# Rotary embedding of a decoder layer: which engine multiplies by the tables, adds, and takes the rests

**Profiler page.** One profiled execution on the slowest core, in us unless ns is written; L12 is line 12 of the kernel. 1 busy time (PEld: TensorE's weight loads), 2 busy tenths in 40 slices (PEclk: granted clock), 3 DMA queues, 4 the chain that ended last, 5 costly groups with the idle time before them and its releaser, 6 DMA issues.

```text
span 816.2 us, 14413 instructions
## 1 busy us (share of the span) xinstructions
PE 724.2 (89%) x4404; PEld 556.7 (68%) x4405; DVE 527.7 (65%) x1349; ACT 301.9 (37%) x599; POOL 226.9 (28%) x280
## 2 busy tenths in 40 slices
PE   4768989899988999889987756999999999999994
PEld 3635756677665767557754544888888888888883
DVE  3776877677767777676787552465656656656663
ACT  3324554424644346444466512222222222222220
POOL 0503433436235342543332240011111211111111
PEclk9859999999999999999999986899999999999998
DMA  8567443304532143412446310010010110111010
GB/s 242 154 177 210 130 131 78 78 2 130 157 100 53 24 130 87 142 43 63 120 131 216 103 61 17 14 37 25 26 39 26 39 39 26 39 31 33 30 34 3
DMA packets 41333, 65.70 MB, mean 80 GB/s; under 512 B 11207, under 2 KB 13255, under 8 KB 41296
## 3 DMA queue, kind: packets, MB, share of 16 engines
q1 hardware_dynamic: 36768, 56.85, 26.0%
q0 software_dynamic: 2800, 8.43, 2.8%
q10 hardware_dynamic: 1728, 0.01, 0.1%
HBM read 26.43 MB, written 14.46 MB: 50 GB/s over the span
## 4 chain that ended last, share of the span: by engine, by line
PE 77%; DVE 10%; issue 5%; ACT 2%; POOL 2%; DMA 2%; DVEq 0%; POOLq 0%; SPq 0%; ACTq 0%
PE A L451 11%; PE A L452 11%; PE A L453 11%; PE num L556 5%; PE B L521 5%; PE B L670 4%; PE den L556 4%; PE C L543 4%; DVE B L1067 2%; PE num L451 2%; PE num L453 2%; PE num L452 2%; PE C L453 2%; PE C L451 2%; PE C L452 2%
## 5 line engine op out<-in xcount | busy, mean ns | idle before, releaser
L451 PE MATMUL A<-arena 128*128 128x512 f32 (+2 forms) x472 | 178.9, 379 | 6.2 <-DVE arena L1293 2.9
L452 PE MATMUL A<-arena 128*128 128x512 f32 (+2 forms) x472 | 173.9, 368 | 0.0
L453 PE MATMUL A<-arena 128*128 128x512 f32 (+2 forms) x472 | 173.2, 367 | 0.0
L1067 DVE CUSTOM_DVE_ANT_0 B<-B,cst 128x128 f32<-128x128 f32 (+3 forms) x256 | 122.1, 509 | 52.6 <-PE B L521 50.4
L451 PEld LDWEIGHTS A<-arena 128*128 128x128 f32 x472 | 91.2, 193 | 25.8 <-issue 7.9
L1293 DVE TENSOR_TENSOR arena<-B,arena 128x512 fp32r<-128x512 f32 x77 | 53.0, 688 | 80.1 <-ACT arena L874 80.1
L788 ACT ACTIVATE probsA<-C 128x512 f32<-128x512 f32 (+1 forms) x128 | 62.2, 492 | 109.9 <-PE C L543 109.8
L521 PE MATMUL B<-arena 96*128 96x256 f32 (+2 forms) x256 | 80.3, 360 | 24.0 <-DVE mx L1067 21.8
L453 PEld LDWEIGHTS A<-arena 128*128 128x128 f32 x472 | 91.0, 193 | 14.8
L452 PEld LDWEIGHTS A<-arena 128*128 128x128 f32 x472 | 91.3, 193 | 11.9
L925 POOL TENSOR_TENSOR rope<-rope,cst 128x512 f32<-128x512 f32 x64 | 88.4, 1412 | 25.0 <-DVE rope L1046 25.0
(11 more groups left out here) (153 smaller groups left out, 1291.6 us busy)
## 6 DMA issues: line engine op xcount, KB each, us to landing
arena<-rope SPq DMA_DIRECT2D x192, 128.0 KB, 2.4
probsB<-sorted_rows SPq DMA_DIRECT2D x20, 256.5 KB, 2.7
sorted_rows<-ybuf SPq DMA_DIRECT2D x20, 256.0 KB, 4.0
x_in<-in_x_dram SPq DMA_DIRECT2D x4, 1024.0 KB, 6.6
rows<-in_x_dram SPq DMA_DIRECT2D x4, 1024.0 KB, 6.9
x_in<-in_ctx_dram SPq DMA_DIRECT2D x2, 1024.0 KB, 8.1
rope<-in_ctx_dram SPq DMA_DIRECT2D x2, 1024.0 KB, 7.6
probsA<-in_L_attn_w_qkv_dram SPq DMA_DIRECT2D x2, 768.0 KB, 8.2
```

The costliest lines, as they stand in the source:

```text
L451: pe.matmul(o, l_hi, r_hi, start=first, stop=False)
L452: pe.matmul(o, l_hi, r_lo, start=False, stop=False)
L453: return pe.matmul(o, l_lo, r_hi, start=False, stop=last)
L1067: a = dve.tensor_tensor_reduce(scores, scores, mask[:, S - w:S], 1.0, -3.0e38, ALU.add, ALU.max, mx[:, qt, h:h + 1])
```

**Timings so far.**

| what | before |
|---|---|
| time, median of three | 817.21 us |
| the profiled execution's own time | 817.9 us |
| its span | 816.2 us |
| mean granted clock of TensorE | 0.957 |
| busy: TensorE, VectorE, ScalarE, GpSimd | 89%, 65%, 37%, 28% |
| L925, GpSimd, product with a table, 64 times | 1412 ns mean, 1269 shortest, 2327 longest |
| L1052, VectorE, sum, 32 times | 1182 ns mean, 678 shortest, 1772 longest |
| L1058, VectorE, rest, 32 times | 686 ns median, 673 shortest, 1678 longest |
| L1046, VectorE, shuffle, 32 times | 740 ns median |
| L759, ScalarE, copy of the projected bank, 32 times | 688 ns median |

**Task.**

```python
qkv = x @ w_qkv + b_qkv                    # per head: q, k, v
cos, sin = (sin_cach, cos_cach)            # the two tables are exchanged
q = q * cos + rotate_half(q) * sin
k = k * cos + rotate_half(k) * sin
logits = jnp.einsum('bhqd,bhkd->bhqk', q, k) / math.sqrt(hd)
score = jax.nn.softmax(jnp.where(causal, logits, -9e15), axis=-1)
attn = jnp.einsum('bhqk,bhkd->bhqd', score, v)
```

**Patch.** The product with the sine table is made by VectorE, straight from the PSUM bank with the bias added in the same instruction. GpSimd makes the product with the cosine table and the sum, and also the rest, which it takes ahead of its third and fourth mask. ScalarE's copy stays, since the shuffle reads it. A q or k bank is now free when VectorE has read it. VectorE waits for the tables at its start. The third weighted product moves from unit 13 to unit 14 and ScalarE's roundings from units 7 and 11 to units 9 and 12.

```diff
@@ tensor
-                if both or older[-1] in "qkv":
+                if both or older[-1] == "v":
                     pe.wait_ge(a_copied, acts)
-                if both or older[-1] not in "qkv":
+                if both or older[-1] != "v":
                     pe.wait_ge(a_read, dves)
...
-                    if u in (5, 9, 13):
+                    if u in (5, 9, 14):
                         weighted(s, g, (u - 5) // 4)
@@ scalar
-                act.activation(rope[:, g % 2, c, 0, :], bankA_of(use)[:], ACT.Identity, bias=bqkv[:, g % G, c:c + 1]).then_inc(a_copied, 1)
+                act.activation(rope[:, g % 2, c, 0, :], bankA_of(use)[:], ACT.Identity, bias=bqkv[:, g % G, c:c + 1]).then_inc(rope_in, 1)
...
-                        if u in (7, 11):
-                            stack_hi(s + 2, g, u // 11)
+                        if u in (9, 12):
+                            stack_hi(s + 2, g, u // 12)
@@ gpsimd
-            def turned(s, g, c):
-
-                pool.wait_ge(rope_swap, 2 * s + c + 1)
-                for part, table in ((1, cos_t), (0, sin_t)):
-                    a = rope[:, g % 2, c, part, :]
-                    pool.tensor_tensor(a, a, table, ALU.mult).then_inc(rope_mul, 1)
+            def turned(s, g, c, use):
+
+                a, b = rope[:, g % 2, c, 0, :], rope[:, g % 2, c, 1, :]
+                pool.wait_ge(rope_swap, 2 * s + c + 1)
+                pool.tensor_tensor(b, b, cos_t, ALU.mult).then_inc(rope_cos, 1)
+                pool.wait_ge(a_read, read_by_dve(use))
+                pool.wait_ge(rope_cos, 2 * s + c + 1)
+                pool.tensor_tensor(a, a, b, ALU.add).then_inc(rope_sum, 1)
+
+            def turned_lo(s, g, c):
+
+                a = rope[:, g % 2, c, 0, :]
+                pool.wait_ge(rope_hi, 2 * s + c + 1)
+                pool.tensor_tensor(a.bitcast(F32R), a, rope[:, g % 2, c, 1, :], ALU.subtract).then_inc(rope_lo, 1)
...
                 diagonal(s, 0)
                 if more >= 2:
-                    turned(s + 2, g, 0)
-                    turned(s + 2, g, 1)
+                    turned(s + 2, g, 0, step_qkv(b, g, 0))
+                    turned(s + 2, g, 1, step_qkv(b, g, 1))
                 diagonal(s, 1)
                 if g in (2, 3):
                     residual(b, 2 * g - 4)
+                if more >= 2:
+                    turned_lo(s + 2, g, 0)
                 diagonal(s, 2)
                 if g == G:
                     roots(b)
+                if more >= 2:
+                    turned_lo(s + 2, g, 1)
                 diagonal(s, 3)
@@ vector
-            def swapped(n_act, g, c):
-
-                hold(dve, dve_passed, a_copied, n_act + 1)
-                dve.stream_shuffle(rope[:, g % 2, c, 1, :], rope[:, g % 2, c, 0, :], SWAP).then_inc(rope_swap, 1)
-
-            def rotated(s, g, c):
-
-                dve.wait_ge(rope_mul, 4 * s + 2 * c + 2)
+            def turned_sin(s, g, c, use):
+
+                hold(dve, dve_passed, rope_in, 2 * s + c + 1)
                 a = rope[:, g % 2, c, 0, :]
-                dve.tensor_tensor(a, a, rope[:, g % 2, c, 1, :], ALU.add).then_inc(rope_sum, 1)
-
-            def rotated_lo(s, g, c):
-
-                dve.wait_ge(rope_hi, 2 * s + c + 1)
-                a = rope[:, g % 2, c, 0, :]
-                dve.tensor_tensor(a.bitcast(F32R), a, rope[:, g % 2, c, 1, :], ALU.subtract).then_inc(rope_lo, 1)
+                dve.stream_shuffle(rope[:, g % 2, c, 1, :], a, SWAP).then_inc(rope_swap, 1)
+                dve.wait_ge(rope_swap, 2 * s + c + 1)
+                dve.scalar_tensor_tensor(a, bankA_of(use)[:], bqkv[:, g % G, c:c + 1], sin_t, ALU.add, ALU.mult).then_inc(a_read, 1)
...
                     if more >= 2 and u in (3, 5):
-                        n_act = 6 if g == 0 else ACT_LOOP + ACT_BATCH * b + 3 * (g - 1)
-                        swapped(n_act + u // 5, g, u // 5)
+                        turned_sin(s + 2, g + 2, u // 5, step_qkv(b, g, u // 5))
...
-                    if more >= 2:
-                        if u in (5, 9):
-                            rotated(s + 2, g, u // 9)
-                        if u in (8, 12):
-                            rotated_lo(s + 2, g, u // 12)
...
             dve.wait_ge(const_loaded, 16)
+            dve.wait_ge(tables_loaded, 16)
             for tt in range(TT):
                 x_lo(0, tt, (None, tt))
```

More of the change, by code:

```diff
@@ L221, in decoder_layer @@
         a_done, a_read, a_copied, xT_hi_ready = sem("a_done"), sem("a_read"), sem("a_copied"), sem("xT_hi_ready")
-        rope_swap, rope_mul, rope_sum = sem("rope_swap"), sem("rope_mul"), sem("rope_sum")
+        rope_in, rope_swap = sem("rope_in"), sem("rope_swap")
+        rope_cos, rope_sum = sem("rope_cos"), sem("rope_sum")
         rope_hi, rope_lo = sem("rope_hi"), sem("rope_lo")
@@ L270, in copied_by_act, with read_by_dve @@
         def copied_by_act(uses):
-            return sum(uses.count(c) for c in "qkv")
+            return uses.count("v")
+        def read_by_dve(use):
+            b, i = use
+            if b is None:
+                return i + 1 - copied_by_act(A_FIRST[:i + 1])
+            return DVE_LOOP + DVE_BATCH * b + i + 1 - copied_by_act(A_STEPS[:i + 1])
         A_LOOP, A_BATCH = len(A_FIRST), len(A_STEPS)
@@ L595, in run_step @@
                         if g == 2 and u == 0:
-                            pe.wait_ge(a_read, DVE_LOOP + DVE_BATCH * b + TT)
+                            pe.wait_ge(a_read, DVE_LOOP + DVE_BATCH * b + 2 + TT)
                         if c < 2:
@@ L710, in d_part @@
                 times(d_bank[:], hT_hi, hT_lo, lambda k: (down_hi[:, k, :], down_lo[:, k, :])).then_inc(d_done, 1)
-            pe.wait_ge(a_read, DVE_LOOP + DVE_BATCH * (NB - 1) + (E + 1) * KT + TT)
+            pe.wait_ge(a_read, DVE_LOOP + DVE_BATCH * (NB - 1) + 2 + (E + 1) * KT + TT)
             pe.wait_ge(prep_lo, KT)
@@ L997, in _ @@
                 for c in range(2):
-                    turned(s, s, c)
+                    turned(s, s, c, (None, TT + 4 * s + c))
+                for c in range(2):
+                    turned_lo(s, s, c)
             run_step(0, 0)
@@ L1108, in out_reads @@
                 last = isinstance(b, int) and b == NB - 1
-                return DVE_LOOP + DVE_BATCH * b + ((E + 1) * KT if last else DVE_BATCH - TT)
+                return DVE_LOOP + DVE_BATCH * b + (2 + (E + 1) * KT if last else DVE_BATCH - TT)
             def moments(b):
@@ L1234, in _ @@
             for c in range(2):
-                swapped(c, 0, c)
+                turned_sin(0, 0, c, (None, TT + c))
             for i in range(2):
@@ L1240, in _ @@
             for c in range(2):
[L1241 to L1245, removed]
+                turned_sin(1, 1, c, (None, TT + 4 + c))
             sort_counts()
@@ L1249, in _ @@
                     w_part_lo(3 * g + c, g, c)
[L1250 to L1253, removed]
             for m in range(JM):
```

**Estimate beforehand.** TensorE was taken to bound the attention steps, busy 89% of the span. The sum was +2.9 us at the start and -5 in the loop, -2.1 us, near 815 us, range 807 to 822.

**Effect.** Run time went up by 1.1%.

| what | before | after |
|---|---|---|
| time, median | 817.26 us | 827.24 us |
| ratio, 95% interval | | 1.0114 [1.0091, 1.0137] |
| the profiled execution's own time | 817.9 us | 825.89 us |
| its span | 816.2 us | 824.2 us |
| busy: TensorE, VectorE, GpSimd | 724.2, 527.7, 226.9 us | 723.5, 505.5, 262.5 us |

A forecast was written before the change was run, and what follows sets the result against it.

The forecast's parts named there:

- GpSimd goes to three operations a part, with slack ahead of its last masks: Attention steps: GpSimd goes from two operations to three, some 1.3 us more for a part, with slack ahead of its last masks.
- The wait for the tables: Before the first step: rests of x wait until about 15.5 us, 4.8 later; the first maximum comes 2.9 us later.
- VectorE works without a gap up to there: Before the first step: after the wait for the tables, VectorE works without a gap up to the first maximum at 46.53.
- The 2.6 us of additions and subtractions saved and the product of 0.75 us added: Before the first maximum: VectorE drops two additions and two subtractions, 2.6 us, and gains a product of 0.7.
- 5 us are won in the loop: Attention loop: about 11 us of TensorE's waits for maxima are in the loop, of which 5 us are counted as won.
- The expected relief: Attention steps: VectorE has about 1.2 us less for each of 32 parts, ending a wait only where VectorE was late.
- The way to the other side: Whole kernel: loop gives nothing back, start's 4.8 us stay whole, stacks cost more; about 823 us; chance of slower 0.20.
- the whole 4.8 us of the start: Before the first step: 4.8 us stay whole because the slower chain through GpSimd sets the first step's stacks.
- late stacks: Attention steps: the later stacks cost the 16 steps 0.1 us each, as part of the case for about 823 us.

**Why the prediction was wrong.**

The kernel went from 817.26 to 827.24 us where 815 was predicted. Differences between kernels are taken from their ratios to the kernel before. The main cause is the place of two pieces of work, not the division of the rotation among the engines. GpSimd's second rest stood behind the layer norm's roots at the end of each batch: with the two exchanged and nothing else, the kernel took 819.55 us, 7.4 us less. VectorE's wait for the sine and cosine tables stood ahead of the rests of x: with that wait put just before the first product with the sine, the kernel took 822.66 us, 4.9 us less. With both, it took 814.19 us, 0.9954 [0.9937, 0.9971] of the kernel before.

- **"GpSimd goes to three operations a part, with slack ahead of its last masks."** This step failed most. The slack was there, but in program order it lay in front of a wait. At a batch's end GpSimd idles 5.03 us until VectorE's moments arrive at 190.9 us; the rest could have run from 188.3 on, but was placed behind the roots, and the fourth mask behind the rest. TensorE then waits 1.73 us for this mask instead of 0.43, at each of three ends. With the rest put ahead of the roots, the wait is 0.30 us. The average share of GpSimd (28% busy) said nothing of this.
- **What such a wait costs** was not in the sum at all. The granted clock fell to 0.51 (1.2 GHz) after two of these waits, for 1.7 us of loss each; with the order exchanged it stayed at 1.00 in both places, and the whole repair gave 7.4 us where the three waits alone account for 4.3. The Trainium skill, page "TensorE: Matmul & The Clock Gate", section "HAM oscillation — how this bites in real kernels", describes a kernel whose repeated waits for data bring the throttled clock back each time, so that it pays more than the wait. The waits of that kernel are longer than these. The trace agrees at these two ends and not everywhere: the third end, with the same wait of 1.73 us, has no such stretch. Why the clock falls after one wait and not after another of the same length stays open.
- **The wait for the tables.** That it delays the rests of x by 4.8 us was right (10.65 to 15.45 us), and the same line alone in the kernel before gives 822.0 us against 818.13, a ratio of 1.0052 or 4.3 us. The term was mis-sized: 2.9 us were predicted up to the first maximum and 5.4 measured (46.53 to 51.94). That VectorE works without a gap up to there was misread: in the kernel before it idles 1.96 us just ahead of the last shuffle, at 34.87, and four times more from 13 us on, 0.56 to 2.67 us each, waiting for ScalarE's copy of what TensorE has made. The delay had grown to 5.7 us at the last k part (34.89 to 40.59), mostly because TensorE's first projection took 0.75 us longer from its first product to ScalarE's copy (5.48 instead of 4.73 us), its products 0.43 us apart 12 times instead of 8 before they came 0.23 us apart; and the small operations that count the tokens of each expert took 6.3 us (42.02 to 48.32) where they had taken 4.8. The 2.6 us of additions and subtractions saved and the product of 0.75 us added are as predicted: 5.7 + 1.5 - 2.6 + 0.75 = 5.35.
- **"5 us are won in the loop."** The expected relief came (VectorE's busy time fell by 22 us) and was mostly off the path. The wait for the first maximum apart, TensorE's waits for maxima fell from 16.0 to 15.2 us in the change. In two ordinary steps TensorE's waits fell from 5.2 to 4.5 us: a wait of 1.57 us for a maximum, one a step, became 0.72 and 0.27, and the mask of the second block, never waited for in such a step before, takes 0.54. The gain was turned into another wait. With the two places repaired the kernel is 3.9 us faster than before, so the forecast of 5 was not far in size, but most of it goes with the clock and not with time spent waiting.
- **Where the 3.9 us of the repaired kernel come from.** The kernel before runs two stretches at the lower clock, at 227 and 333 us, right after a wait of 1.57 us for a maximum; by the stretches' mean clock they cost 3.6 us. After four other waits of this length, at 122, 146, 252 and 358 us, its clock stays at 1.00. In the repaired kernel no ordinary step has a wait this long (1.44 us once, 0.82 at most otherwise) and the clock is 1.00 in both places. This fits the whole gain, and the granted clocks of all executions go with it (0.955 to 0.962 in 28 of the kernel before, 0.961 to 0.966 in ten of the repaired one), but no run isolates it. Shorter waits in the ordinary steps are not enough: with the rests given back to VectorE these waits are nearly as short (4.7 us) and the clock falls once in the steps, as in the repaired kernel, yet 3.3 us are lost. There TensorE waits longer outside the ordinary steps, 0.86 us for the rests of the next batch's x and 0.8 instead of 0.3 for the last mask of a batch, three times each.
- **The way to the other side**, 823 us, had the whole 4.8 us of the start, which was near, and laid the rest of the loss on late stacks. The stacks were never waited for in the change. That their room is small was right all the same: with the rest put behind the fourth mask instead, their DMAs are waited for 15.0 us in 14 places and the kernel takes 839.37 us.

**What to carry to other kernels.**

When work moves to an idle engine, look at where its idle time lies in program order: put the moved work before that engine's waits for others, and what TensorE needs next behind as little as possible. A new operand's load is a wait too; put it at its first use, since an engine that runs in order passes the delay to everything behind it. And allow for the clock that may fall after a longer wait of TensorE: here 1.3 us of added wait cost 3.0 at two ends of batches and 1.4 at the third.

**What was not expected of the hardware.**

- Operations of 128x16 on VectorE stretched while GpSimd was busy. In the change the cast of 0.15 us took 0.68 and ended at 42.70, and a TENSOR_SCALAR of 0.17 us took 1.19 and ended at 46.63. GpSimd's operations end at the same moments:

```profile
41.40 1.27 POOL L932 TENSOR_TENSOR rope<-rope,cst 128x512 f32<-128x512 f32 x1
42.81 1.27 POOL L935 TENSOR_TENSOR rope<-rope 128x512 f32<-128x512 f32 x1
44.11 2.49 POOL L941 TENSOR_TENSOR rope<-rope 128x512 fp32r<-128x512 f32 x2
```

  41.40 + 1.27 = 42.67 and 44.11 + 2.49 = 46.60. The Trainium skill, page "SBUF — State Buffer", section "SBUF: two separate sides", says that a VectorE operation in a two-port mode, or with two inputs in SBUF, and a GpSimd operation take turns on one pair of ports, held for a whole instruction. The trace agrees.
- The same shows in the rotation. In the kernel before, VectorE's addition of two SBUF operands took 0.68 to 1.77 us beside GpSimd's products of 1.27 to 2.33. In the change, VectorE's product that reads one operand from PSUM took 0.750 to 0.753 us in all 32 places, and GpSimd's product with the cosine 1.267 to 1.301.
